# A delta-rule solve on VectorE: decay before update inside a block, the weighing one block later, and another order on ScalarE

**Trace summary.** How to read it: one execution, slowest core, us unless ns; L and a number is a source line. 1 busy time by engine, 2 the same in 40 slices (tenths; PEclk the granted TensorE clock), 3 DMA queues, 4 the chain that set the end, 5 groups by cost and what they waited for, 6 DMA issues and landing times. The chain is left out here.

```text
span 620.2 us, 14829 instructions
## 1 busy us (share of the span) xinstructions
PE 419.6 (68%) x5688; PEld 301.3 (49%) x5688; DVE 516.3 (83%) x1900; ACT 280.7 (45%) x506; POOL 322.1 (52%) x703
## 2 busy tenths in 40 slices
PE   4898395498939899325079997622897415792668
PEld 3666375375617566123038855421784113681527
DVE  4976758636689999999999989899996999999243
ACT  5215531777576655515066266340627233333170
POOL 1653000400468887398878149886662988830000
PEclk9978759588869877857589997565899567897589
DMA  9500000000002471081001000810000000000003
GB/s 189 146 1 1 2 0 1 0 1 2 4 0 71 121 155 45 27 113 27 1 1 71 2 0 16 175 20 0 2 2 1 1 2 2 2 1 0 4 0 132
DMA packets 35414, 20.72 MB, mean 33 GB/s; under 512 B 25616, under 2 KB 31120, under 8 KB 35216
## 3 DMA queue, kind: packets, MB, share of 16 engines
q1 hardware_dynamic: 35344, 19.78, 13.7%
HBM read 11.45 MB, written 8.32 MB: 32 GB/s over the span
## 5 line engine op out<-in xcount | busy, mean ns | idle before, releaser
L1431 DVE TENSOR_TENSOR psum<-psum,arena 128x200 f32<-128x200 f32 (+5 forms) x192 | 87.2, 502 | 0.0
L1435 DVE TENSOR_TENSOR arena<-arena,psum 128x200 f32<-128x200 f32 (+5 forms) x192 | 85.9, 493 | 0.0
L518 PE MATMUL psum<-hnT,keep 128*128 128x512 f32 x128 | 70.6, 702 | 20.6 <-ACT kqs L750 18.2
L577 PE MATMUL psum<-sq,keep 128*128 128x512 f32 x48 | 33.9, 872 | 67.1 <-DVE gbuf L1451 67.1
L1395 DVE SCALAR_TENSOR_TENSOR psum<-arena,psum 128x58 f32<-128x58 f32 (+6 forms) x368 | 67.8, 262 | 0.0
L615 PEld LDWEIGHTS psum<-keep,gbuf 128*128 128x128 f32 x248 | 58.2, 310 | 14.9 <-DVE gbuf L1480 6.0
L1009 POOL TENSOR_TENSOR arena<-arena 128x240 f32<-128x240 f32 (+14 forms) x120 | 54.5, 455 | 9.4
L615 PE MATMUL psum<-keep,gbuf 128*128 128x128 f32 x248 | 55.9, 375 | 5.1 <-DVE gbuf L1480 5.1
L1008 POOL TENSOR_TENSOR arena<-arena 128x240 f32<-128x240 f32 (+14 forms) x120 | 54.1, 451 | 9.4
L1006 POOL TENSOR_TENSOR arena<-arena 128x240 f32<-128x240 f32 (+14 forms) x120 | 51.3, 428 | 9.4
L518 PEld LDWEIGHTS psum<-hnT,keep 128*128 128x128 f32 x128 | 27.5, 225 | 57.1 <-ACT kqs L750 26.6
(11 more groups left out here) (226 smaller groups left out, 1028.7 us busy)
## 6 DMA issues: line engine op xcount, KB each, us to landing
scratch<-s SPq DMA_DIRECT2D x24, 256.0 KB, 2.7
arena<-scratch SPq DMA_DIRECT2D x24, 256.0 KB, 5.3
arena<-in_xT_dram SPq DMA_DIRECT2D x3, 672.0 KB
out_dram<-h SPq DMA_DIRECT2D x7, 256.0 KB, 2.0
keep<-in_late_dram SPq DMA_DIRECT2D x1, 1453.5 KB, 6.9
arena<-in_early_dram SPq DMA_DIRECT2D x1, 896.0 KB, 5.2
arena<-in_xT_dram SPq DMA_DIRECT2D x1, 588.0 KB
out_dram<-h SPq DMA_DIRECT2D x1, 192.0 KB, 1.9
```

The lines of the kernel that those rows point to most:

```text
L518: mm(psum[:, o, :], wproj[1 - w][:, c * 128:(c + 1) * 128], hnT[:, b:b + 4].rearrange("p b j t -> p (b j t)"), start=True, stop=True).then ...
L577: mm(psum[:, x, :], late_("headsum"), sq[:, j, :], start=True, stop=True).then_inc(bank_filled, 1)
L1431: done(hh, tt(ps(S * hh, (w, a), (1, w)), ps(2 * S + 192 * hh + k * w, (0, a), (1, w)), key(hh, a + k, (1, a), (0, w)), ALU.mult))
L1435: done(hh, tt(col(hh, 0, a), col(hh, 0, a), ps(S * hh, (w, a), (1, w)), ALU.add))
```

**Timings so far.**

| | before |
|---|---|
| median of 3 runs | 619.22 us |
| the profiled execution: its time / its span | 621.74 / 620.2 us |
| VectorE busy | 516.3 us (83%), 1900 instructions |
| TensorE busy | 419.6 us (68%) |
| GpSimd busy | 322.1 us (52%) |
| ScalarE busy | 280.7 us (45%) |
| VectorE busy, 178 to 270 us (solve 0) | 91.81 of 92.00 us |
| VectorE busy, 272 to 375 us (solve 1) | 99.91 of 103.00 us |
| VectorE busy, 381 to 471 us (solve 2) | 86.81 of 90.00 us |
| VectorE busy, 477 to 571 us (solve 3) | 92.57 of 94.00 us |

**Computes.**

```python
def step(S, x):
    qt, kt, vt, bt, gt = x
    S = S * jnp.exp(gt)[..., None, None]               # decay ("fade")
    kv = jnp.einsum('bhk,ebhkv->ebhv', kt, S)
    delta = (vt[None] - kv) * bt[..., None]            # b and g are zero for experts not chosen
    S = S + kt[None, :, :, :, None] * delta[..., None, :]
    ot = jnp.einsum('bhk,ebhkv->ebhv', qt * scale, S)
    return (S, ot)
...
core = jnp.einsum('ble,eblhv->blhv', w_full, o)        # the two experts' outputs, weighed
gate = _silu((h @ Wg).reshape(Bs, Ls, H, DV))
core = core * jax.lax.rsqrt(jnp.mean(core * core, axis=-1, keepdims=True) + 1e-05)
core = core * o_norm_weight * gate
return core.reshape(Bs, Ls, VDIM) @ Wo
```

**Modification.** Inside a block the rows below are decayed before the update, and the update multiplies with a key that already holds the fade of its row: a new table KI of keys times fade, made by GpSimd for each solve, with fade an exponential that ScalarE takes once. The value of the next row follows the update of that row and its waits. Weighing and summing a block (the old L1413 and L1425) move into the next block, after its first and second rows; only the last block is weighed at its own end. ScalarE, from c = 1 on, copies the upper part of the next solve's scores and takes its exponentials (scored, decays3, decays) ahead of the residual and gate stages instead of behind them. The second half_gate of c = 2 comes one block earlier, and coefs one block earlier for c = 0 and 1. The number of VectorE instructions in a solve stays.

```diff
@@ -66,9 +66,9 @@
 PAST_AT = places_of(lambda a, n: n if a else 0)
 
 
-def steps_to(c, b):
-
-    return 184 * c + 27 * min(b, 6) + 22 * (b > 6)
+def steps_to(c, upper=False):
+
+    return 184 * c + (27 * UPPER + 7 if upper else 0)
 
 
...
@@ -817,8 +819,6 @@
                     f(V[:, 4 * i:4 * i + 4, :].rearrange("p b c -> p (b c)"), psum[:, o, :], ACT.Silu).then_inc(bank_free, 1)
 
             def gates(c):
-                if c == 0:
-                    act.wait_ge(routed, 1)
                 for i in range(8):
                     o = filled()
                     f(GT[:, :, 4 * i:4 * i + 4, :].rearrange("p j b t -> p b j t"),
@@ -859,6 +859,8 @@
             first_values()
             scores(0)
             log_and_exp()
+            act.wait_ge(routed, 1)
+            f(fade[:], gg[:], ACT.Exp).then_inc(fade_made, 1)
             decays3(0)
             norms(0)
             decays(0, 1)
@@ -889,13 +891,15 @@
                 if c == 1:
                     scores(3, 0)
                 values(c)
+                if c + 1 < NC:
+                    log_and_exp()
+                    scored(c + 1, 1)
+                    decays3(c + 1)
+                    decays(c + 1, 1)
                 residual(c - 1)
                 gates(c)
                 log_and_exp()
                 if c + 1 < NC:
-                    scored(c + 1, 1)
-                    decays3(c + 1)
-                    decays(c + 1, 1)
                     scored(c + 1, 0)
             last_squares(0)
             act.wait_ge(gated, 2 * NC - 2)
@@ -941,12 +945,13 @@
             nc.gpsimd.memset(S1[:, :, :, 0, 0:1].rearrange("p h b x -> p (h b) x"), 0.0).then_inc(s1_zero, 1)
             nc.gpsimd.memset(ar(CT0 + T, (TP, 2 * TP)), 0.0)
             nc.gpsimd.memset(ar(KQS0, (64, 64)), 0.0).then_inc(kqs_zero, 1)
+            link(nc.gpsimd.memset(ar(KK0[0], (1, 4 * 992)), 0.0))
 
             def logs(c, part):
 
                 if c:
                     for hh in range(2):
-                        pool.wait_ge(head_step[hh], steps_to(c - 1, UPPER if part else 7))
+                        pool.wait_ge(head_step[hh], steps_to(c - 1, True) if part else steps_to(c))
                 for b, (a, n) in enumerate(BLOCKS):
                     if (b < UPPER) == bool(part):
                         w = 2 * (ROWS - a)
@@ -978,6 +983,12 @@
                     m = r - 1 + (15 if r > 1 else 15)
                     tt(ar(KK0[c % 2] + 32 * r, (992, 2), (32, n), (1, m)), ar(KQS0 + 64 * r + 1, (2048, 2), (64, n), (1, m)),
                        grid(minus, 2 * T, r, (T, 2), (1, n), (0, m)), ALU.mult).then_inc(kk_made, 1)
+                pool.wait_ge(kk_made, 3 * c + 2)
+                pool.wait_ge(fade_made, 1)
+                for r, n, d in ((1, 3, 3), (4, 25, 4)):
+                    last = tt(ar(KI0[c % 2] + 4 * r, (4 * T, 2), (4, n), (1, d)), ar(KK0[c % 2] + 33 * r - 1, (992, 2), (33, n), (-1, d)),
+                              grid(fade, H * TP, 2 * c * TP + r, (TP, 2), (1, n), (0, d)), ALU.mult)
+                last.then_inc(kk_made, 1)
...
@@ -996,7 +1007,7 @@
             def solve(c):
 
                 pool.wait_ge(decays3_made, c + 1)
-                pool.wait_ge(kk_made, 2 * c + 2)
+                pool.wait_ge(kk_made, 3 * c + 3)
                 for r in range(T - 1, -1, -1):
                     v = ar(G30 + 8 * r, (1, 8))
                     link(tt(v, v, ar(W30 + 8 * r, (1, 8)), ALU.mult))
...
@@ -1357,13 +1368,27 @@
                     ins.then_inc(head_step[hh], 1)
                     steps_of[hh] += 1
 
+                def weighed_block(hh, b):
+                    a, n = BLOCKS[b]
+                    w = 2 * (ROWS - a)
+                    done(hh, tt(ps(S * hh, (w, n), (1, w)), ar(GA0 + 1682 * hh + 60 * a, (58, n), (1, w)),
+                                ps(2 * S + 384 + 2 * T * hh + 2 * a, (0, n), (1, w)), ALU.mult))
+
+                def sum_block(hh, b):
+                    a, n = BLOCKS[b]
+                    w = 2 * (ROWS - a)
+                    if c == 0 and b == 0:
+                        dve.wait_ge(x_zero, 1)
+                    done(hh, nc.vector.tensor_reduce(xx(1024 * hh + 33 * a, (32, n), (1, w // 2)),
+                                                     ps(S * hh, (w, n), (2, w // 2), (1, 2)), AX.X, ALU.add))
+
                 dve.wait_ge(g_made, 4 * c + 2)
-                dve.wait_ge(kk_made, 2 * c + 2)
+                dve.wait_ge(kk_made, 3 * c + 3)
                 dve.wait_ge(coef_done, 3 * c + 3)
...
                 for b, (a, n) in enumerate(BLOCKS):
-                    w = 2 * (ROWS - a)
+                    w, top = 2 * (ROWS - a), a + n - 1
                     if b == UPPER:
...
@@ -1377,27 +1402,52 @@
                         at = 3 * S + 192 * hh if a else (3 - hh) * S
                         return ps(at + (s - a) * w, *([] if m is None else [(w, m)]), (1, w))
 
+                    def value(hh, r):
+                        done(hh, stt(col(hh, r), now(hh, r), bk[:, c % 2, hh, r:r + 1], ar(M0 + MASK_AT[b] + (r - a) * w, (1, w)),
+                                     ALU.mult, ALU.mult))
+
+                    def decay(hh, r):
+                        x = now(hh, a, r - a)
+                        done(hh, tt(x, x, ar(ST0 + STEP_AT[-1] * hh + STEP_AT[b] + (r - a - 1) * w, (0, r - a), (1, w)), ALU.mult))
+
+                    entered = list(steps_of)
                     for hh in range(2):
                         after(hh)
                         if hh and not a:
-                            dve.wait_ge(head_step[0], steps_to(c, 6))
+                            dve.wait_ge(head_step[0], entered[0])
                         done(hh, nc.vector.tensor_copy(now(hh, a, n), col(hh, a, n)))
-                    for r in range(a + n - 1, a - 1, -1):
-                        mask = ar(M0 + MASK_AT[b] + (r - a) * w, (1, w))
-                        for hh in range(2):
-                            after(hh)
-                            done(hh, stt(col(hh, r), now(hh, r), bk[:, c % 2, hh, r:r + 1], mask, ALU.mult, ALU.mult))
+                    for hh in range(2):
+                        after(hh)
+                        value(hh, top)
+                    for hh in range(2):
+                        decay(hh, top)
+                    ready, nearest = list(steps_of), [0, 0]
+                    for r in range(top, a, -1):
                         for s in range(r - 1, a - 1, -1):
                             for hh in range(2):
                                 if s == r - 1:
-                                    after(hh)
-                                k0 = KK0[c % 2] + 992 * hh + 32 * r + s
+                                    dve.wait_ge(head_step[hh], ready[hh])
+                                k0 = KI0[c % 2] + 4 * T * hh + 4 * r + r - 1 - s
                                 done(hh, stt(now(hh, s), col(hh, r), arena[:, k0:k0 + 1], now(hh, s), ALU.mult, ALU.add))
-                        if r > a:
+                                if s == r - 1:
+                                    nearest[hh] = steps_of[hh]
+                        for hh in range(2):
+                            dve.wait_ge(head_step[hh], nearest[hh])
+                            value(hh, r - 1)
+                        if r - 1 > a:
                             for hh in range(2):
-                                after(hh)
-                                x = now(hh, a, r - a)
-                                done(hh, tt(x, x, ar(ST0 + STEP_AT[-1] * hh + STEP_AT[b] + (r - a - 1) * w, (0, r - a), (1, w)), ALU.mult))
+                                dve.wait_ge(head_step[hh], steps_of[hh] - 1)
+                                decay(hh, r - 1)
+                        ready = list(steps_of)
+                        if b and r == top:
+                            for hh in range(2):
+                                dve.wait_ge(head_step[hh], entered[hh])
+                                weighed_block(hh, b - 1)
+                            weighed_at = list(steps_of)
+                        if b and r == top - 1:
+                            for hh in range(2):
+                                dve.wait_ge(head_step[hh], weighed_at[hh])
+                                sum_block(hh, b - 1)
                     if a:
                         past = [ps(2 * S + 192 * hh, (w, n), (1, w)) for hh in range(2)]
                         for hh in range(2):
@@ -1406,25 +1456,11 @@
                         for hh in range(2):
                             done(hh, nc.vector.tensor_copy(ps(3 * S + 384 + 48 * hh, (1, w)),
                                                            ar(PA0 + PAST_AT[-1] * hh + PAST_AT[b] + (n - 1) * w, (1, w))))
-                    else:
-                        for hh in range(2):
-                            after(hh)
-                    for hh in range(2):
-                        done(hh, tt(ps(S * hh, (w, n), (1, w)), col(hh, a, n),
```

(41 more changed lines are left out.)

**Predicted.** The prediction took VectorE to bound the kernel from 178 to 571 us, so only its work or idle time counts. It summed 619.2 - 8.4 + 0.9 + 0.3 = 612.0 us, range 608.0 to 615.5.

**After the run.** Change in run time: -1.4%.

The changed kernel takes 610.54 us (median of 4 runs, 609.88 to 612.14) against 619.18 us before (median of 4 in the same comparison): a ratio of 0.986 with a 95% interval of 0.9829 to 0.9891, faster by 8.6 us. The forecast was 612.0 us, 608.0 to 615.5.

A forecast was written before the change was run, and what follows sets the result against it.

The forecast's parts named there:

- the whole 8.4 us go: Starts of solves 2 and 3: VectorE's wait for ScalarE's exponentials, 8.4 us in total, vanishes once they precede residual and gates.
- nothing is to be had inside the blocks: Blocks of the solves: reordering the same VectorE instructions saves 0 us, since no waits between dependent instructions are seen.
- The strongest way to the other side: ScalarE, held at the exponentials until GpSimd's sums, delays residual and gates; lower scores come late, 621 us; slower given 0.03.
- the start of solve 0: Solve 0 waits longer for GpSimd's keys behind two more products, about 0.21 + 0.57 us, with their wait some 0.9 us.
- The half gate's 3.0 us, said to stay: VectorE's 3.0 us wait for the squares, from TensorE's core stage that follows the solve before, should stay.
- 0.3 us had been added for them: Moved weighing leaves the short copy without a companion before the rows' decay: at most 0.5 us added, 0.3 in the sum.

**Why the prediction was right, and by how much it missed.**

**The main cause.** The kernel became 8.6 us faster because VectorE no longer waits at the start of solves 2 and 3 for ScalarE's exponentials. That wait was 8.4 us before and is none in the trace after. ScalarE now makes the exponentials of the next solve ahead of the residual and gate stages: those of solve 2 end at 345 us, where VectorE wants them at 370 us, while before they began at 371 us. With only the moves outside the blocks (ScalarE's order; an earlier half gate, which is VectorE's four products of one half of the previous solve's core with its gate; earlier coefficients, VectorE's small products with the norms) the old kernel took 611.72 us instead of 618.59, ratio 0.9882 (0.9841 to 0.9922). With ScalarE's order and the half gate put back, and everything else of the change kept, it took 619.34 us, ratio 1.0021 (0.9992 to 1.0051).

**That the whole 8.4 us go: right, and two edits share it.** The prediction gave it to ScalarE's order alone, and that is enough: with the half gate put back and that order kept the kernel took 611.31 us and had no such wait. But the earlier half gate of solve 2 would have done solve 3's part by itself: with ScalarE's order put back and the half gate kept early, 2.2 us of waiting returned at solve 2 and none at solve 3 in the trace, and the median time was 614.44 us, not 619. The half gate comes at 409.9 us instead of 429.2, and the values, residual and gates of ScalarE follow it; the two gains overlap and don't add.

**That nothing is to be had inside the blocks: right.** The prediction read from equal spacing that the two heads already covered each other's dependences. After the reordering a pair of values still takes 0.35 us and six updates 1.04 us (1.05 before). Two kernels with the same moves outside the blocks compare directly: without the half gate's wait the four solves sum to 370.2 us with the old blocks and to 370.8 us with the new ones and their keys, 0.5 us more when not rounded. So the new order gains nothing there.

**Two terms that the prediction put at nothing, and that nearly cancel.** Solve 1 became 1.5 us shorter (95.1 to 93.7 us) and solve 3 1.1 us longer (92.9 to 94.0 us), and neither comes from the order inside the blocks. Nearly all of both lies in the twelve products per solve of a block's rows with their decays, which read both operands from the arena, the one tensor that holds most tiles (L1405 before, L1455 after). In solve 1 they went from 5.1 to 3.8 us of busy time, in solve 3 from 3.7 to 4.9 us; in the old kernel with only the outer moves they took 3.1 and 5.1 us. The first pair in solve 1, before and then after:

```profile
274.57 1.51 DVE L1405 TENSOR_TENSOR psum<-arena 128x32 f32<-128x32 f32 x2
```

```profile
276.52 0.32 DVE L1455 TENSOR_TENSOR psum<-arena 128x32 f32<-128x32 f32 x2
```

In solve 3 the first pair goes the other way, 0.32 us before and 1.47 us after; what ran beside these pairs stands in the last section. Solve 1 took 93.2 to 93.7 us in the five traced kernels with the earlier coefficients, and 94.9 and 95.1 us in the two without. Among the five are the old kernel with only the outer moves and the changed kernel with ScalarE's order and the half gate put back, and of the change's parts these two have the earlier coefficients alone in common. Solve 3 took 93.5 to 94.2 us in the four kernels in which it starts without a wait, and 92.7 to 92.9 us in the three in which it waits: about 1 us of the gain is given back there.

**What ScalarE pays: nothing, as foreseen.** The strongest way to the other side, residual and gates held up until the lower scores come late, did not happen. From the end of the values to the end of the gates ScalarE takes 26.3 us in solves 1 and 2, before and after, since TensorE paces these stages. Four more table loads run, 1.28 us each, 23 instead of 19, and they fit into time in which ScalarE waited for TensorE before. The Trainium skill, page "ScalarE: Activation LUTs", section "What ACT_TABLE_LOAD costs", gives about 1283 ns for the load, and the trace agrees with 1283 ns on the mean. The same section adds a drain of about 1380 ns to each switch; here the next activation starts 1.29 us after the load does (341.22 to 342.51 us), and no drain is seen.

**The term that was mis-sized: the start of solve 0.** The prediction added 0.9 us for GpSimd's two new products, and the wait for them did grow by 0.8 us (1.66 to 2.49 us). But the solve starts 1.9 us later behind its first transpose, 12.6 instead of 10.7 us. The other 1.1 us are the four first transposes, 4.20 and 4.22 us a pair instead of 3.63 and 3.68. The change also enlarges the arena to hold its new table. Making the arena 19200 instead of 18700 elements in the old kernel, and nothing else, gave 4.16 and 4.21 us: the tiles' new places cost it, not the new work.

**The half gate's 3.0 us, said to stay, were 1.6 us in the profiled run.** In six other traces, of kernels with and without the change's parts, it is 2.1 to 3.6 us, so I don't put the 1.4 us down to the change. Their cause stays open.

**The sum.** From the first transpose of solve 0 to the closing transposes of solve 3 the stretch went from 404.2 to 395.9 us, 8.3 us less: 8.5 us of starts, 1.4 us at the half gate and 0.4 us in the solves gained, 1.9 us lost at solve 0. The solves' 0.4 us are mainly solve 1's 1.5 us less solve 3's 1.1 us. The rest of the span's 9.6 us lies in the stages before and after. So the closeness of the forecast, 612.0 us against 610.54, is in part luck: in these traces solve 0's start cost 1.0 us more than said, while the half gate, the solves (0.3 us had been added for them) and the other stages gave 1.4, 0.7 and 1.3 us that were not foreseen.

**What to carry to other kernels.**

Read a reordering from start-to-start spacing first: if an instruction that must wait for another starts as soon behind it as one that need not, the waits are already covered, and a new order of the same instructions has nothing to shorten, as here. Then look at the idle time in front of each round on the busy engine and ask what its releaser did before: here a few us of work stood behind 26 us of stages at another engine's pace, and moving it ahead took away both waits. When two edits can remove the same wait, undo each alone and both together, or one of them gets the credit of the other.

**What the runs showed of the hardware.**

A stream transpose can depend on where its tiles lie. With 500 elements more in front of the tiles behind the arena, the transposes of 128x992 and 128x1024 went from 1.87 and 1.89 us on the mean to 2.14 and 2.15 us, while the closing transposes of the solves, of the same operation from the same tile with other steps, stayed at 1.89 and 1.90 us. Why this pattern and not the other minds the place was not tried.

VectorE's products of two operands in the arena took a time that goes with what GpSimd ran beside them. The first such pair of solve 3 took 0.32 us before and 1.47 us after; in the second case GpSimd's two 128x288 products for the decays' logarithms ran at the same time. These are VectorE's line before, and VectorE's and GpSimd's after:

```profile
482.18 0.32 DVE L1405 TENSOR_TENSOR psum<-arena 128x32 f32<-128x32 f32 x2
```

```profile
472.34 1.47 DVE L1455 TENSOR_TENSOR psum<-arena 128x32 f32<-128x32 f32 x2
```

```profile
472.15 1.60 POOL L961 TENSOR_TENSOR arena<-arena,gg 128x288 f32<-128x288 f32 x2
```

VectorE's pair ends at 473.81 us, 0.06 us behind GpSimd's at 473.75 us. The long pair of solve 1 before does the same, 276.08 us behind GpSimd's 276.02 us (274.42 us, 1.60 us). The short pair of solve 1 after began at 276.52 us beside a GpSimd product that ended at 276.68 us, and took 0.32 us. So the length goes with how much of GpSimd's products was still to run, and the profile counts the time as VectorE's busy time, not as a wait.

The Trainium skill, page "GPSIMD Engine Reference", section "Key points", says that GpSimd shares its memory interfaces with VectorE, and that they contend when a VectorE instruction reads two operands from SBUF, as this one does. The traces agree with it, 0.32 against 1.47 us, but no run moved GpSimd's products alone.
